# Second attention: the causal triangle of the maximum pass, moved from a TensorE product with an identity to VectorE's own instruction

### Which function is being tuned?

```python
attn = jnp.einsum('bhqd,bhkd->bhqk', q, k) / math.sqrt(HEAD_DIM)
attn = attn + alibi_bias(seq_len, N_HEADS)[None] + causal_mask(seq_len)[None, None]
attn = jax.nn.softmax(attn, axis=-1)
y = jnp.einsum('bhqk,bhkd->bhqd', attn, v)
```

### Which lines change?

In a diagonal chunk the second product is gone. VectorE takes such a chunk by one `tensor_tensor_reduce`: it adds a bf16 row of zeros that ends in the triangle (0 or -1e30) to the scores in PSUM, writes the sums back to PSUM and gives their maximum. Chunks off the diagonal keep `tensor_reduce`. The second pass still adds its triangle by a product; there the triangle is now the stationary operand and the identity the moving one, so one tile serves both passes, and the second constant is gone. A small statistics buffer now lies in a tile that is unused at that time.

```diff
         if second:
-            masks = sb(tag + "masks", [P, 2, P], BF16)
-            bnr = sb(tag + "bnr", [P, NT - TPB, 6])
+            causal = sb(tag + "causal", [P, HALF], BF16)
+            bnr = yT.rearrange("p a k c -> p (a k c)")[:, 0:(NT - TPB) * 6].rearrange("p (t s) -> p t s", s=6)
...
-                        diag = second and qt * P < kh * HALF + w <= (qt + 1) * P
                         last = nc.tensor.matmul(out[:, 0:w], QT[0:W, h, qt * P:(qt + 1) * P], KT[0:W, h, kh * HALF:kh * HALF + w],
-                                                start=True, stop=not diag)
-                        if diag:
-                            last = nc.tensor.matmul(out[:, w - P:w], ident_b[:], masks[:, 0, :], start=False, stop=True)
+                                                start=True, stop=True)
...
                         if diag:
-                            last = nc.tensor.matmul(out[:, 0:P], ident_b[:], masks[:, 1, :], start=False, stop=True)
+                            last = nc.tensor.matmul(out[:, 0:P], causal[:, HALF - P:HALF], ident_b[:], start=False, stop=True)
...
-                        nc.vector.tensor_reduce(mx[:, x[1] // C % 2, j, qt, kh:kh + 1], out[:, 0:w], AX.X, ALU.max).then_inc(freed_dve, 1)
+                        dst = mx[:, x[1] // C % 2, j, qt, kh:kh + 1]
+                        if second and qt * P < kh * HALF + w <= (qt + 1) * P:
+                            nc.vector.tensor_tensor_reduce(out=out[:, 0:w], in0=out[:, 0:w], in1=causal[:, HALF - w:HALF], scale=1.0,
+                                                           scalar=LOWEST, op0=ALU.add, op1=ALU.max, accum_out=dst).then_inc(freed_dve, 1)
+                        else:
+                            nc.vector.tensor_reduce(dst, out[:, 0:w], AX.X, ALU.max).then_inc(freed_dve, 1)
...
                     nc.vector.memset(mx[:], NEG)
-                    nc.vector.tensor_copy(masks[:, 0, :], core.const("mask_qk"))
-                    nc.vector.tensor_copy(masks[:, 1, :], core.const("mask_kq")).then_inc(masked, 1)
+                    nc.vector.memset(causal[:, 0:HALF - P], 0.0).then_inc(masked, 1)
+                    nc.vector.tensor_copy(causal[:, HALF - P:HALF], core.const("mask_qk")).then_inc(masked, 1)
+                    dve.wait_ge(masked, START + 2)
```

### What did one profiled run look like?

The page is one execution under the profiler, slowest core; times in us unless marked ns, Lnnn a source line. Parts: engine busy times, 40 slices in busy tenths (PEclk is TensorE's granted clock), DMA queues, the critical chain, the costliest instruction groups (busy, mean ns, idle before and its releaser), DMA issues. The chain is left out here.

```text
span 2755.6 us, 38804 instructions
## 1 busy us (share of the span) xinstructions
PE 2581.0 (94%) x14106; PEld 1255.9 (46%) x14106; DVE 1872.7 (68%) x4022; ACT 1269.7 (46%) x1936; POOL 788.3 (29%) x760
## 2 busy tenths in 40 slices
PE   5987999999999999897999998899999999899998
PEld 3543333333333332354565665445544554555665
DVE  7868888788787885585664335787777776466334
ACT  4431666566566667543212322365454556321321
POOL 2545214132141300155424541311121110234441
PEclk8997999999999999899999999999999999999999
DMA  4004430331303400001303654634223440311565
GB/s 126 1 17 92 64 52 19 58 56 21 58 24 53 64 1 2 1 1 55 109 20 101 158 119 114 118 50 71 48 54 57 65 59 2 115 35 35 139 156 161
DMA packets 162592, 175.76 MB, mean 64 GB/s; under 512 B 19090, under 2 KB 135762, under 8 KB 162258
## 3 DMA queue, kind: packets, MB, share of 16 engines
q1 hardware_dynamic: 146948, 152.57, 25.4%
q0 software_dynamic: 12416, 17.84, 3.9%
q10 hardware_dynamic: 3040, 2.88, 0.4%
HBM read 116.32 MB, written 56.13 MB: 63 GB/s over the span
## 5 line engine op out<-in xcount | busy, mean ns | idle before, releaser
L1862 DVE TENSOR_REDUCE a_mx<-a_bank 128x1 f32<-128x512 f32 (+3 forms) x1792 | 1034.6, 626 | 241.7 <-PE a_bank L1595 173.1
L1730 ACT ACTIVATE a_E<-a_bank 128x1024 f32<-128x1024 f32 (+3 forms) x896 | 796.2, 931 | 401.5 <-PE a_bank L1653 273.7
L1595 PE MATMUL a_bank<-a_KT,a_QT 96*128 96x512 bf16 (+4 forms) x1792 | 572.3, 368 | 25.6 <-DVE a_mx L1862 15.2
L1653 PE MATMUL a_bank<-a_QT,a_KT 99*128 99x512 bf16 (+4 forms) x1792 | 505.1, 357 | 3.9 <-DMA a_QT<-a_mT 1.8
L1668 PE MATMUL a_bank<-a_E,a_Vg 128*32 128x512 f32 (+3 forms) x3584 | 437.3, 560 | 0.7 <-ACT a_E L1730 0.7
L1595 PEld LDWEIGHTS a_bank<-a_KT,a_QT 96*128 96x128 bf16 (+1 forms) x1792 | 152.0, 98 | 490.1 <-DVE a_mx L1862 307.5
L1653 PEld LDWEIGHTS a_bank<-a_QT,a_KT 99*128 99x128 bf16 (+1 forms) x1792 | 169.6, 98 | 173.5 <-ACT a_E L1730 31.4
L435 POOL TENSOR_TENSOR f_hl<-f_hT,f_hh 128x512 f16<-128x512 f32 x96 | 110.9, 1156 | 340.3 <-ACT f_hh L452 340.3
L903 PE MATMUL d_bank<-wdT,d_hT 128*128 128x256 f32 (+1 forms) x768 | 192.4, 393 | 4.2 <-DVE d_hT L1100 4.2
L1014 ACT ACTIVATE d_silu<-d_bank 128x512 f32<-128x512 f32 x96 | 57.1, 595 | 270.0 <-PE d_bank L888 270.0
L903 PEld LDWEIGHTS d_bank<-wdT,d_hT 128*128 128x128 f32 (+1 forms) x768 | 140.2, 191 | 63.2 <-issue 43.6
(11 more groups left out here) (235 smaller groups left out, 3633.9 us busy)
## 6 DMA issues: line engine op xcount, KB each, us to landing
parts<-a_parts SPq DMA_DIRECT2D x64, 384.0 KB, 2.6
a_QT<-parts SPq DMA_DIRECT2D x180, 128.0 KB, 5.9
a_KT<-parts SPq DMA_DIRECT2D x180, 128.0 KB, 9.1
d_wgu<-in_L_ffn_w_gate SPq DMA_DIRECT2D x64, 176.0 KB
d_wgu<-in_L_ffn_w_up SPq DMA_DIRECT2D x64, 176.0 KB
d_wd<-in_L_ffn_w_down SPq DMA_DIRECT2D x64, 176.0 KB
normalised<-d_xn SPq DMA_DIRECT2D x8, 1152.0 KB, 4.7
acc<-d_zero SPq DMA_DIRECT2D x2, 4224.0 KB, 16.4
```

Source lines behind the costliest of these rows:

```text
L1595: last = nc.tensor.matmul(out[:, 0:w], QT[0:W, h, qt * P:(qt + 1) * P], KT[0:W, h, kh * HALF:kh * HALF + w], start=True, stop=not diag)
L1653: last = nc.tensor.matmul(out, KT[:, h, kt * P:(kt + 1) * P], QT[:, h, half * HALF + c0:(half + 1) * HALF], start=True, stop=not diag)
L1730: nc.scalar.activation(E[:, u % 2, 2 * pair:2 * pair + 2, c0:HALF], bank[:, 2 * pair:2 * pair + 2, c0:HALF], ACT.Exp).then_inc(exps, 1)
L1862: nc.vector.tensor_reduce(mx[:, x[1] // C % 2, j, qt, kh:kh + 1], out[:, 0:w], AX.X, ALU.max).then_inc(freed_dve, 1)
```

### How long did it take before?

| | before |
|---|---|
| median of 3 runs | 2764.04 us (2758.51 to 2764.95) |
| the profiled execution | 2757.35 us, span 2755.6 us |
| TensorE matmul busy | 2581.0 us, 94% |
| VectorE busy | 1872.7 us, 68% |
| ScalarE busy | 1269.7 us, 46% |
| triangle products of the maximum pass (line 1598) | 512, 112.3 us busy, 222 ns each |

### What did the forecast say?

The prediction took TensorE's in-order queue to bound the second attention. 40 us saved there less 15 us given back through later bank releases by VectorE made 25 us less: 2739 us, range 2695 to 2810.

### Faster or slower?

Change in run time: -0.42%.

| | before | after |
|---|---|---|
| median of 7 runs | 2758.51 us (2751.51 to 2764.95) | 2744.40 us (2742.53 to 2754.80) |
| ratio | | 0.9958, 95% interval 0.9938 to 0.9978 |

The change makes the kernel 14 us faster by the medians, 12 us (6 to 17) by the ratio.

What follows compares the result with a forecast made beforehand.

Steps and rivals of the forecast that it cites:

- TensorE paces the stage: Second attention: TensorE sets the pace, busy 98.78 us of a 100 us stretch, VectorE 70.60 and ScalarE 57.03.
- taking products out of its queue shortens it: TensorE's in-order queue: removing 512 products shortens the stage if VectorE frees the three chunk banks in time.
- the products were worth 40 us: TensorE's queue: 512 products at 60 to 150 ns are 31 to 77 us; 40 us taken, part of the gap staying.
- the new instruction makes one pass over the columns: VectorE, diagonal chunks: sum and running maximum in one pass, judged from about 1.05 ns a column and 150 ns fixed.
- it costs 50 to 150 ns more: VectorE: the running maximum makes each of 512 instructions 50 to 150 ns dearer, 26 to 77 us in all.
- later releases give 15 us back: Second attention: VectorE frees the chunk banks later, which gives back about 15 us of TensorE's saving.
- 80 to 85%: VectorE's expected busy share of a shorter stage in the second attention, not yet the limit.
- The other side: VectorE: new instruction at half the rate adds 171 us, stage 75 us longer, 2839 us; slower given 0.26.
- 40 less 15: The forecast's sum: 40 us saved on TensorE less 15 us from later bank releases, so 25 us less.

### Why was the prediction right on the sign and too high on the gain?

**The main cause.** The kernel got faster, by 14 us of the medians (ratio 0.9958, interval 0.9938 to 0.9978), because 512 short products, which added the causal triangle, left the queue of TensorE, which sets the pace of most of the second attention, while VectorE took their work over at a price of a few us. With the products gone and VectorE's plain maximum in place, the triangle left out, the kernel was 17 us faster (12 to 23); with VectorE's new instruction in place and the products put back, it was 2 us slower than before (1 faster to 6 slower). The two together make the 14 us within their intervals.

**That TensorE paces the stage, and that taking products out of its queue shortens it: right in the main.** The attention runs in 16 groups of four heads, each in twelve units, one for a tile of 128 keys and half of the queries. Nine units of twelve got shorter without the products; the first three, which hold six of the products, by 0.35 us, the full 58 ns of each. Three units did not, and there VectorE or another step sets the pace.

**That the products were worth 40 us, from 60 to 150 ns each: too high, and the step that failed first.** The 150 ns were read off a product with the values that follows a triangle product. After the change that product still starts 150 ns behind the score that now stands ahead of it: the gap belongs to what follows. The forecast had left part of the gap to the successor; all of it stayed. What the triangle product itself held was 58 ns in front of a product with the values and 60 in front of a score (medians of how much nearer the next start came), 30 us over 512. The Trainium skill, page "TensorE: Matmul & The Clock Gate", section "Wait — 56ns, not 53.3ns?", gives 55.6 ns from start to start for 128 columns at the full clock; the trace comes close, at 58 to 60. The Trainium skill, same page, section "Back-to-back issue gap", gives about 81 ns for a product of 128 columns in a stream where each loads its own weights, which as an estimate would be 41 us over 512; the trace does not agree here, as 128-column products that follow each other, each with its own weights, start 59 ns apart (median of 270 before).

**Why 30 us of queue gave only 17.** The profiled executions show three places. First, 50 of the 512 products lay in the opening of the attention, ahead of its first exponential; the opening took 79.7 us before, 77.5 with the products gone and a plain maximum, and 81.0 with the change, with 19.9, 23.3 and 29.8 us of it at a granted clock of 0.5, a scatter in which 3 us can't be seen. The other 462 hold 27 us, and the steady part behind the opening, up to the last exponential, got 18.9 us shorter. Second, without the products 3.4 us of this part, in the first group, ran at that low clock, and before none did: that group got no shorter, where the next two got 1.54 us shorter each. Third, VectorE: it takes the maximum of each block of up to 512 scores and so frees the PSUM bank that TensorE fills next. With the products gone, TensorE's next start behind a block that the diagonal does not cross came 10 ns later at the mean, 2.1 us over the 221 behind the first group: it fills sooner and then waits. Where VectorE took these blocks over 128 columns instead of 512, this fell to 0.1 us, and a group with little other work got 1.78 us shorter by the loss of its products instead of 1.54, of 1.86 us that they held. Behind the first group the products held 24.9 us; 19.0 came out, and 22.3 with VectorE relieved. The last 2.6 us were not traced to one place.

**That the new instruction makes one pass over the columns: right.** It took 706 ns for 512 columns and 296 for 128, 1.07 ns a column where the plain maximum has 1.05.

**That it costs 50 to 150 ns more, and that later releases give 15 us back: too high, and the step that failed second.** By durations the forecast was near: 18 ns more for the pass (mean of the four widths), and 142 ns for a read of the accumulator behind it. But the read starts together with VectorE's next instruction. From start to start the new instruction takes at least 605 ns for 512 columns where the plain maximum takes 597, and chunk by chunk the next start came 8 ns later at the median, 17 at the mean. At that mean the queue pays an estimated 9 us for 512, not 26 to 77, and the time shows 2 us (1 faster to 6 slower) with the products in place; the steady part alone got 3.0 us longer. The Trainium skill, page "Vector Engine (DVE) Microarchitecture Reference", section "5.2 Measured stream behaviour on trn2", gives 1.0417 ns a column and about 75 ns an instruction after overlap in the queue, as an estimate 608 ns for 512 columns; the trace agrees, at 605 where the new instruction is shortest, and not at the 650 that it took ahead of another of its kind. VectorE was busy for 74% of the stretch of 655 us, not 80 to 85% (26 to 77 us more in a stage 25 us shorter would have been 77 to 85%). Where VectorE really was given more to do, by a small copy beside the plain maximum that delays the next instruction by 74 ns at each of the 512 chunks, the kernel was 20 us slower than without the copy: so the forecast that VectorE's queue time is paid for was sound, and the size that was put on it was not.

**The other side, the instruction at half the rate and 2839 us: did not happen**, as the pass shows.

The two misses differ in kind. For TensorE the right measure was taken, the distance to the next start, but part of the successor's gap was counted to the product. For VectorE no row had the instruction, and what it would add was guessed. Both terms were too large and they partly cancel in the sum: 40 less 15 was forecast, 17 less 2 was measured. That the total came nearer than its terms is luck.

### What carries over to other kernels?

Price an instruction by the distance from its start to the next start in a stretch without idle time, on both engines, by the mean as well as the shortest, and check whether a long distance belongs to it or to its successor: take the distance in front of the same successor behind another product of the same size. Moving a small mask from TensorE to VectorE paid here, where VectorE makes a pass over the data anyway and the mask rides on it. Where two engines hand each other banks, look at the stage piece by piece: a saving on the one that paces on average is lost in the pieces that the other paces.

### What did the runs show of the hardware that was not expected?

A two-input instruction with a running maximum, reading and writing PSUM, is recorded as a pass and a read of the accumulator of 142 ns; the next instruction of VectorE starts at the same time as that read. Against a plain maximum of the same width the next start came 8 ns later at the median and 17 at the mean (349 chunks): 8 at the median where a plain maximum followed, 49 where the next was of the new kind again (120 of them). What decides between 8 and some 50 ns is not shown. Durations on VectorE therefore overlap: added up over the stretch of 655 us they are 614 us after and 521 before, 93 more. The busy time, which counts an overlap once (484.50 us after, 461.59 before), still overstates the work added: 23 us more busy for some 9 us of queue. A copy of 16 columns, 203 ns in its record, delays its successor by 74 ns, four times the mean price of adding the mask.
